# Linear attention with routed experts: the second tile of a sequence takes the first tile's sums as a state

**Profiler page.** One profiled execution on the slowest core, in us unless ns is written; L12 is line 12 of the kernel. 1 busy time (PEld: TensorE's weight loads), 2 busy tenths in 40 slices (PEclk: granted clock), 3 DMA queues, 4 the chain that ended last, 5 costly groups with the idle time before them and its releaser, 6 DMA issues.

```text
span 683.3 us, 8726 instructions
## 1 busy us (share of the span) xinstructions
PE 523.0 (77%) x2408; PEld 366.2 (54%) x2408; DVE 452.4 (66%) x1021; ACT 232.3 (34%) x572; POOL 432.4 (63%) x391
## 2 busy tenths in 40 slices
PE   4996997989989899898963019999999999960000
PEld 2553555545545455555543017888888988850000
DVE  1678789889898998989986204555555555533573
ACT  2225242343324333333323003333333333320655
POOL 3445262786868868688677722777777777774332
PEclk9999899999999999999975559999999999985555
DMA  8000700114101115100011572767767767614785
GB/s 252 9 7 10 262 16 0 36 43 156 48 26 39 47 36 160 40 32 25 23 51 52 160 267 72 244 235 224 248 229 246 236 219 244 220 52 142 221 238 156
DMA packets 49460, 85.77 MB, mean 126 GB/s; under 512 B 7107, under 2 KB 31685, under 8 KB 49285
## 3 DMA queue, kind: packets, MB, share of 16 engines
q1 hardware_dynamic: 40196, 65.40, 30.0%
q0 software_dynamic: 9088, 18.76, 7.9%
q10 hardware_dynamic: 128, 1.07, 0.6%
HBM read 54.07 MB, written 34.30 MB: 129 GB/s over the span
## 4 chain that ended last, share of the span: by engine, by line
POOL 30%; issue 10%; DMA 4%; PE 3%; DVE 2%; ACT 2%; SPq 0%; POOLq 0%; ACTq 0%
POOL ytok L1043 22%; POOL disp L968 7%; DMA pf<-ytok 3%; ACT xin L621 1%; POOL pf L1049 1%; DMA disp<-x1b,slot 1%; DVE zz L929 1%; DVE stats L933 1%; POOL pf L955 1%; PE CUM L335 1%; DVE nb L923 0%; DMA xt<-disp 0%; DMA ytok<-yo,xt 0%; PE CUM L442 0%; PE CUM L443 0%
## 5 line engine op out<-in xcount | busy, mean ns | idle before, releaser
L1043 POOL DMA_INDIRECT ytok<-yo,xt x156 | 151.2, 969 | 71.4 <-issue 47.0
L955 POOL TENSOR_TENSOR pf<-qk,v 128x1024 f32<-128x1024 f32 x64 | 126.8, 1985 | 103.1 <-PE CUM L337 91.9
L335 PE MATMUL CUM<-pf,tri 128*128 128x512 f32 x256 | 130.9, 614 | 13.6 <-DVE zz L662 13.3
L913 DVE TENSOR_TENSOR raw<-CUM,raw 128x512 f32<-128x512 f32 x78 | 53.9, 692 | 60.7 <-PE CUM L444 60.7
L662 DVE TENSOR_TENSOR zz<-CUM,qs 128x1024 f32<-128x1024 f32 x64 | 77.9, 1216 | 1.4
L671 DVE TENSOR_REDUCE ctxt<-zz 128x128 f32<-128x1024 f32 x64 | 77.9, 1217 | 1.2
L335 PEld LDWEIGHTS CUM<-pf,tri 128*128 128x128 f32 x256 | 46.0, 196 | 51.5 <-issue 49.7
L968 POOL DMA_INDIRECT disp<-x,slot x64 | 63.1, 987 | 16.3 <-issue 16.0
L968 POOL DMA_INDIRECT disp<-x1b,slot x64 | 62.9, 982 | 16.6 <-issue 16.6
L492 ACT ACTIVATE ex<-QKV,c_mone 128x256 f32<-128x256 f32 x64 | 30.0, 469 | 117.1 <-PE QKV L318 117.1
L317 PE MATMUL QKV<-wqkv,xT 128*128 128x384 f32 x128 | 56.2, 522 | 17.0 <-DVE qk L635 16.2
(11 more groups left out here) (158 smaller groups left out, 952.7 us busy)
## 6 DMA issues: line engine op xcount, KB each, us to landing
split<-wpk SPq DMA_DIRECT2D x39, 640.0 KB, 4.2
xt<-disp SPq DMA_DIRECT2D x39, 260.0 KB, 4.0
pf<-ytok SPq DMA_DIRECT2D x16, 512.0 KB, 4.1
xin<-x SPq DMA_DIRECT2D x16, 256.0 KB, 3.0
wpk<-split SPq DMA_DIRECT2D x1, 4096.0 KB, 12.4
out<-xin SPq DMA_DIRECT2D x16, 256.0 KB, 2.5
ytok<-yo,xt POOLq DMA_INDIRECT x156
fill<-raw SPq DMA_DIRECT2D x2, 1040.0 KB, 6.2
```

What stands on the lines that cost most here:

```text
L335: last = mm(dst, tri[:], pf[:, m % PF, h * GT:(h + 1) * GT], start=True, stop=j % 2 == 0)
L913: tt(hh[:, b % 2, c, :], CUM[:, c * GT:(c + 1) * GT], sg[:, b % 2, c, :], ALU.mult).then_inc(S["h_d"], 1)
L955: gtt(pf[:, m % PF, :].rearrange("p (h e d) -> p h e d", e=D, d=D), qk[:, g % 2, j, C:].rearrange("p (h o d) -> p h o d", o=1, d=D).to_bro ...
L1043: nc.gpsimd.indirect_dma_start(ytok, bass.IndirectOffsetOnAxis(xt[:, b % XTB, j, DST_COL:DST_COL + 1].bitcast(U32), 0), yo[:, b % YB, j, : ...
```

**Timings so far.**

| what | value |
|---|---|
| median time | 685.17 us |
| profiled execution, its time | 685.09 us |
| profiled execution, its span | 683.3 us |
| TensorE busy, whole span | 523.0 us (77%) |
| VectorE busy, whole span | 452.4 us (66%) |
| GpSimd busy, whole span | 432.4 us (63%) |
| TensorE busy in 200 to 240 us | 36.66 of 40 us |
| VectorE busy in 200 to 240 us | 35.73 of 40 us |
| ScalarE busy in 200 to 240 us | 15.14 of 40 us |
| GpSimd busy in 200 to 240 us | 30.42 of 40 us |
| granted TensorE clock in 200 to 240 us | 1.00 |

**Task.**

```python
qkv = x @ w_qkv.T + b_qkv
q, k, v = jnp.split(qkv, 3, axis=-1)          # then to heads: b, h, t, 8
q_prime = jax.nn.elu(q) + 1.0
k_prime = jax.nn.elu(k) + 1.0
kv_cumsum = jnp.cumsum(jnp.einsum('bhtd,bhte->bhtde', k_prime, v), axis=2)
context = jnp.einsum('bhtd,bhtde->bhte', q_prime, kv_cumsum)
norm = jnp.einsum('bhtd,bhtd->bht', q_prime, jnp.cumsum(k_prime, axis=2))
out = context / (norm[..., None] + EPS)
x = layernorm(x + out @ w_out.T + b_out)
x = layernorm(x + experts(x))                 # top 2 of 8, F = 256
```

**Patch.** The sums of a tile no longer take in the tile before it. TensorE multiplies the first tile's keys with its values (a 128x128 matrix a sequence), VectorE keeps the 8x8 blocks on its diagonal (`kv`), the second tile's queries are transposed (`qT`, copied by ScalarE), and `kv` applied to them is added in PSUM to the transposed context, where the second tile's transpose is now a matmul with the identity. `transpose_x` and its copy move behind the fourth sum, and GpSimd's products wait for one sum fewer on every second tile.

```diff
             def cumulate(g, j):
...
-                    last = mm(dst, tri[:], pf[:, m % PF, h * GT:(h + 1) * GT], start=True, stop=j % 2 == 0)
-                    if j % 2 == 1:
-                        last = mm(dst, ones[:], pf[:, (m - 1) % PF, h * GT:(h + 1) * GT], start=False, stop=True)
+                    last = mm(dst, tri[:], pf[:, m % PF, h * GT:(h + 1) * GT], start=True, stop=True)
                 last.then_inc(S["cum_p"], 1)
+
+            def state(g):
+                pe.wait_ge(S["qs_d"], g + 1)
+                wait(pe, S["cT_s"], g)
+                for b in (0, 1):
+                    nc.tensor.transpose(TX[:, b * P:(b + 1) * P], qs[:, g % 2, 2 * b + 1, :], ident[:])
+                for b in (0, 1):
+                    last = mm(TX[:, (2 + b) * P:(3 + b) * P], qk[:, g % 2, 2 * b, C:], v[:, g % 2, 2 * b, :],
+                              start=True, stop=True)
+                last.then_inc(S["kv_p"], 1)
 
             def transpose_ctx(t):
                 pe.wait_ge(S["ctx_d"], TILES * (t + 1))
+                pe.wait_ge(S["kv_d"], t + 1)
                 wait(pe, S["x1T_s"], t)
                 for j in range(TILES):
-                    last = nc.tensor.transpose(TX[:, j * P:(j + 1) * P], ctxt[:, t % 2, j, :], ident[:])
+                    dst = TX[:, j * P:(j + 1) * P]
+                    if j % 2 == 0:
+                        nc.tensor.transpose(dst, ctxt[:, t % 2, j, :], ident[:])
+                    else:
+                        mm(dst, ctxt[:, t % 2, j, :], ident[:], start=True, stop=False)
+                        last = mm(dst, kv[:, j // 2, :], qT[:, j // 2, :], start=False, stop=True)
                 last.then_inc(S["cT_p"], 1)
...
                 if t is not None:
                     out_project(t)
                 if g is not None:
+                    state(g)
+                if g is not None:
                     cumulate(g, 2)
                 if n is not None:
                     project(n, 2)
+                if s is not None:
+                    logits(s)
+
+                if g is not None:
+                    cumulate(g, 3)
                 if f is not None:
                     transpose_x(f)
-                if s is not None:
-                    logits(s)
-
-                if g is not None:
-                    cumulate(g, 3)
                 if n is not None:
                     project(n, 3)
...
+            def q_out(g):
+                act.wait_ge(S["kv_p"], g + 1)
+                wait(act, S["cT_p"], g)
+                copy(qT[:].rearrange("p b t -> p (b t)"), TX[:, 0:2 * P]).then_inc(S["qT_s"], 1)
...
+                if g is not None:
+                    q_out(g)
                 if n is not None:
                     exp_v(n, 2)
...
+            def keep_blocks(g):
+                dve.wait_ge(S["qT_s"], g + 1)
+                wait(dve, S["cT_p"], g)
+                if g == 0:
+                    dve.wait_ge(S["blk"], 2)
+                tt(kv[:], TX[:, 2 * P:].rearrange("p (b c) -> p b c", c=C),
+                   blocks[:].rearrange("p (o c) -> p o c", o=1).to_broadcast([P, 2, C]), ALU.mult).then_inc(S["kv_d"], 1)
...
                 if g is not None:
                     apply_q(g, 1)
                     contract(g, 1)
+                if g is not None:
+                    keep_blocks(g)
                 if n is not None:
                     features(n, 2)
...
                 if old >= 0:
-                    pool.wait_ge(S["cum_p"], old + (2 if old % 2 == 0 else 1))
+                    pool.wait_ge(S["cum_p"], old + 1)
```

More of the change, by code:

```diff
@@ L111, in attn_moe_kernel @@
         zz = sb("zz", [P, 2, OUTER])
+        blocks = sb("blocks", [P, C])
+        kv = sb("kv", [P, 2, C])
+        qT = sb("qT", [P, 2, P])
         ctxt = sb("ctxt", [P, 2, TILES, C])
@@ L188, in attn_moe_kernel @@
         m1, rtot = LG[:, at:at + BT], LG[:, at + BT:at + 2 * BT]
-        names = """gp_c gp_s gp_i dv_c rev_d w_in bi_in b1_d raw_g raw_u hi_w lo_w wp_st pad_st
+        names = """gp_c gp_s gp_i blk blk_a dv_c rev_d w_in bi_in b1_d raw_g raw_u hi_w lo_w wp_st pad_st
             xT_p xT_s qkv_p exv_d qk_d ck_p qn_d nrm_d lnn_d rn_d qs_d pr_d cum_p ap_d ctx_d
-            cT_p cT_s op_p r1_d st_d mv_d ln_d rs_d nb_d x1_d x1T_p x1T_s x1b_d lg_p lg_s
+            kv_p qT_s kv_d cT_p cT_s op_p r1_d st_d mv_d ln_d rs_d nb_d x1_d x1T_p x1T_s x1b_d lg_p lg_s
             rt lme_d ede_d rk_p slot_d tail_d cnt_p tab fix_st
@@ L307, in transpose_x @@
                 wait(pe, S["cT_s"], g - 2)
+                wait(pe, S["kv_d"], g - 1)
                 for j in range(TILES):
@@ L405, in _ @@
                     project(n, 2)
-                if f is not None:
-                    transpose_x(f)
                 if s is not None:
@@ L412, in _ @@
                     cumulate(g, 3)
+                if f is not None:
+                    transpose_x(f)
                 if n is not None:
@@ L493, in exp_v @@
                 wait(act, S["pr_d"], TILES * (g - 1))
+                wait(act, S["kv_p"], g - 1)
                 copy(v[:, g % 2, j, :], QKV[:, 2 * C:3 * C]).then_inc(S["exv_d"], 1)
@@ L558, in _ @@
                     exp_v(n, 1)
+                if g is not None:
+                    q_out(g)
                 if n is not None:
                     exp_v(n, 2)
-                if f is not None:
-                    x_out(f)
                 if t is not None:
@@ L567, in _ @@
                     logits_out(s)
+                if f is not None:
+                    x_out(f)
                 if n is not None:
@@ L633, in features @@
                 wait(dve, S["pr_d"], TILES * (g - 1))
+                wait(dve, S["kv_p"], g - 1)
                 wait(dve, S["ck_p"], g - 1)
@@ L988, in _ @@
                                     pattern=[[-1, P]], channel_multiplier=1).then_inc(S["gp_i"], 1)
+            nc.gpsimd.memset(blocks[:], 1.0).then_inc(S["blk"], 1)
+            pool.wait_ge(S["blk"], 1)
+            per_head = blocks[:].rearrange("p (h d) -> p h d", d=D)
+            nc.gpsimd.affine_select(out=per_head, in_=per_head, compare_op=ALU.is_ge, fill=0.0, base=0,
+                                    pattern=[[-D, HEADS], [0, D]], channel_multiplier=1).then_inc(S["blk_a"], 1)
+            pool.wait_ge(S["blk_a"], 1)
+            nc.gpsimd.affine_select(out=per_head, in_=per_head, compare_op=ALU.is_ge, fill=0.0, base=D - 1,
+                                    pattern=[[D, HEADS], [0, D]], channel_multiplier=-1).then_inc(S["blk"], 1)
             def late_constants():
```

**Predicted.** TensorE and VectorE were taken as both nearly full, so only VectorE's waits counted: 6.5 plus 1 less 4.5 gives 3 us in 200, or 5 over 336; with 3 at the end, 685 - 5 - 3 = 677 us, range 666 to 688.

**Outcome.** The kernel now needs 3.6% less time.

The kernel takes 661.19 us (median), beside 686.5 us for the kernel before on the same chip. The ratio is 0.9641, with a 95% interval of 0.9605 to 0.9677: 3.6% faster. One of the four executions of the kernel before took 1451.19 us; it counts as slow and is left out of the ratio, though not of the median. The prediction was 677 us, 666 to 688.

What follows compares the result with a forecast made beforehand.

Steps and rivals of the forecast that it cites:

- The sum: Steady attention stage: with TensorE and VectorE nearly full (36.66 and 35.73 of 40 us), TensorE's gain counts only where VectorE waited.
- The looser wait of GpSimd's products: End of the attention stage: GpSimd's product asks for one sum fewer, moving it and the scatters behind forward, 3 us.
- Half of the steady wait for exponentials and values: Steady attention stage: of VectorE's 12.9 us of such waits in 200 us, 6.5 us would go.
- the forecast 3 us in 200: Steady attention stage: 6.5 plus 1 us of waits saved, less 4.5 for the new operation; 5 us over 336.
- The further 1 us, for the key sums: Steady attention stage: 1 us of VectorE's other waits, 3.6 us for key sums in 200 us, would go.
- The new VectorE operation at 0.42 us a group: Each attention group: one more VectorE operation, sized like the 128x256 one at 416 ns; 4.5 us over 10.7 groups.
- TensorE's saving of 2.4 us a group: Each attention group: matmuls with ones removed, about 4.1 us, less new passes at about 1.7 us with the fill.
- The rival: Routing iterations: new operation and detour TensorE, ScalarE, VectorE over bank TX add 16 x 0.42, 692 us; no own chance given.

**Why the prediction was wrong.**

The main cause of the gain of 25 us is that VectorE's small routing operations no longer stand behind GpSimd's products, that is, no longer last until such a product ends. The kernel before with only these operations rewritten, so that none reads two SBUF tensors or copies within SBUF, took 672.91 us against 686.21: 13.3 us. The other part is that TensorE's sums got shorter by more than the state costs: with the operations rewritten, and GpSimd's products waiting for as many sums as before (the tight wait), the change still brings 672.91 down to 663.36 us, 9.6 us. The shares depend on the order. With the tight wait and the old routing operations, the lighter sums brought only 3.9 us (683.05 us against 686.9), and rewriting the operations then brought 19.7.

- **The sum took VectorE's busy time as fixed and asked only what VectorE waits for.** This step failed. Its busy time held waits that the profile shows as length: a 128x64 copy took 1849 ns at the median before and 195 ns after, and ended when GpSimd's product of keys and values ended. Over the stage, 14.0 us of such length went away (the copy 9.9, a small addition 2.6, the split of weights 1.5), and no term of the sum had them.
- **The looser wait of GpSimd's products was priced at 3 us, at the end of the stage.** That was mis-sized and misplaced. At the end it gave nothing: from the last contraction on, both kernels take the same time within 1 us. In the steady state it decides whether GpSimd is ahead of VectorE when VectorE counts. With the tight wait put back alone, the changed kernel took 683.05 us; with the tight wait put back and the routing operations rewritten, 663.36 us; rewritten and without the tight wait, 662.62 us. So the tight wait costs some 20 us through the standing operations, and through the clock that falls behind them (0.95 on the mean of 120 to 320 us, beside 1.00), and hardly anything by itself.
- **Half of the steady wait for exponentials and values was counted as gone.** This was right: 12.9 us fell to 6.3 us in 200 us. The lighter sums do it: with the routing operations rewritten in both kernels and the tight wait in both, the wait is 11.9 us with the matmuls with ones and 6.0 us with the state, and eight groups of the steady state take 158.33 and 155.78 us, 2.6 us less, close to the forecast 3 us in 200. The further 1 us, for the key sums, did not come (3.6 us in both kernels).
- **These 3 us in 200 were then scaled over 336 us, as if the whole stage were steady.** That was too little for the run-up. In the four groups between VectorE's first contraction at 27.84 us and that at 112.87 us, the change gained 8.5 us (85.0 became 76.6). It is mostly the lighter sums: with the tight wait put back in the changed kernel these groups took 77.5 us, with only the routing operations rewritten in the old one 82.6.
- **The new VectorE operation at 0.42 us a group** was right: 414 ns, 16 times.
- **TensorE's saving of 2.4 us a group** was a little high. TensorE's busy time of two iterations fell from 38.06 to 34.35 us, 1.9 us a group: the new passes added some 2.4 us a group by TensorE's rows, not 1.7. It is needed, though: with matmuls of the old number and size added to the changed kernel again, on top of the state's, and the looser wait kept, TensorE was busy for 39.02 of 40 us and the kernel took 682.87 us.
- **The rival, a detour over the shared bank with no idle time on VectorE to pay for it (692 us),** did not come about: in 120 to 320 us no wait for the blocks or for the bank stands among VectorE's waits.

Neither lever alone gives the old kernel the whole gain. Without the matmuls with ones (a second tile then leaves out its first), and without any state, it took 671.71 us, and with a fourth buffer that loosens the wait 685.29 us; in both, the standing only moved to other routing operations (up to 2.66 and 2.58 us at a time). With the matmuls left out and the wait loosened it took 658.17 us.

What stays open: why the phase between the engines settles so that nearly every pair of iterations had at least one standing operation in the old kernel and in the runs with the tight wait and the old routing operations, and the changed kernel none in its steady state (one, at 93.13 us, ahead of it). The traces show that GpSimd waits for VectorE's features there (1.79 us), which puts the next product behind the counting; that this must stay so under other sizes was not tried.

**What to carry to other kernels.**

When GpSimd and VectorE both work all the time, compare the lengths of like operations before asking what an engine waits for: a 128x64 copy of 1.85 us among others of 0.2 us is a wait in disguise, and here it was on the path. Taking away one such operation only moved the standing to the next (684.69 us with a reduction for the copy, beside 686.9); take all of them off operands that bring them into GpSimd's way, or let GpSimd run ahead so that it is idle when they come. A wait that holds an engine that is not the bottleneck can be expensive by where it puts that engine's next operation.

**What the runs showed of the hardware that was not expected.**

VectorE's operations that copy within SBUF, add a constant from SBUF to SBUF (`edp`) or read two SBUF tensors stood until GpSimd's product ended (1.85 us for a copy of 0.2 us, beside a product of 1.94 us). A result in PSUM did not spare an operation with two SBUF inputs: in the changed kernel with the tight wait, one of 0.23 us took 2.74. The reductions, the operations with one of two inputs in PSUM and those with their only input or their result in PSUM that replaced them did not stand: with them, the mean of every routing operation in the kernel before was under 0.3 us in the steady state. The Trainium skill, page "SBUF — State Buffer", section "Who interferes with whom", has this rule: copies and constant operations within SBUF that run in a two-port mode, and operations with two SBUF inputs, share a port pair with GpSimd, and "Whoever issues first gets the shared pair for the whole instruction"; reductions do not take it. The trace agrees on the kinds of operations and on the whole length. It differs on who is first, as the records show it: the weight product of the run with four buffers begins at 194.29 us, 0.57 us ahead of GpSimd's product, and still ended with it. The holding goes the other way too: in the kernel before, a product that began at 62.20 us, while VectorE split weights (60.92 to 64.39 us, two SBUF inputs), took 3.99 us instead of 1.95.

TensorE's granted clock fell after a long standing. In the run without the matmuls with ones, TensorE stood 3.54 us until 181.59 us for such a delayed VectorE operation, and the clock went to 0.50, its lower level of 1.2 GHz, while matmuls ran again (window, busy columns as above, then the clock):

```profile
176.00:178.00 2.00, 0.95 (x5) 0.42 (x4) 1.86 (x9) 1.48 (x5) 1.53 (x3) 1.00 0.10 33
178.00:180.00 2.00, 0.05 (x1) 0.00 (x0) 2.00 (x2) 0.60 (x1) 1.97 (x2) 1.00 0.11 33
...
182.00:184.00 2.00, 2.00 (x7) 1.39 (x7) 1.88 (x3) 0.43 (x2) 1.97 (x2) 0.50 0.20 67
184.00:186.00 2.00, 2.00 (x10) 1.90 (x10) 1.86 (x9) 0.21 (x2) 1.83 (x2) 0.50 0.01 4
...
188.00:190.00 2.00, 2.00 (x10) 1.22 (x9) 1.00 (x1) 0.21 (x1) 0.00 (x0) 1.00 0.06 19
```

Two passes of a projection took 1.62 us there, beside 0.81 us in the same run when the clock was back at 1.00, its higher level of 2.4 GHz:

```profile
181.59 1.62 PE L317 MATMUL QKV<-wqkv,xT 128*128 128x384 f32 x2 [3.54 <-DVE qk L633]
188.77 0.81 PE L317 MATMUL QKV<-wqkv,xT 128*128 128x384 f32 x2
```

So this standing operation on VectorE was paid for twice. In the kernels before and after, the clock is 1.00 from 120 to 320 us; ahead of that it falls in both, to means of 0.91 and 0.96 in 40 to 80 us.
